# Rows for the experts as pairs of 16-bit halves, turned by two accumulating 16-bit products

**Profiler page.** How to read it: one execution, slowest core, us unless ns; L and a number is a source line. 1 busy time by engine, 2 the same in 40 slices (tenths; PEclk the granted TensorE clock), 3 DMA queues, 4 the chain that set the end, 5 groups by cost and what they waited for, 6 DMA issues and landing times. The chain is left out here.

```text
span 1107.4 us, 25286 instructions
## 1 busy us (share of the span) xinstructions
PE 934.8 (84%) x9152; PEld 701.2 (63%) x9152; DVE 823.1 (74%) x1905; ACT 682.9 (62%) x1320; POOL 495.2 (45%) x610
## 2 busy tenths in 40 slices
PE   4888999999999899995158998892499999999787
PEld 3577899888888888984035665562145555555455
DVE  4676688888888878776147767773589888987396
ACT  3576667676666666751046666662167777777586
POOL 4353444655555564654511010013777677750142
PEclk9799999999999999997579999997569999999999
DMA  8242233222222122201232332111111111110012
GB/s 188 53 106 53 72 80 80 55 53 55 55 48 58 41 60 48 63 12 45 60 91 81 118 104 76 53 30 38 52 50 54 48 50 48 46 42 18 1 22 56
DMA packets 104613, 65.39 MB, mean 59 GB/s; under 512 B 17715, under 2 KB 100116, under 8 KB 104496
## 3 DMA queue, kind: packets, MB, share of 16 engines
q1 hardware_dynamic: 88128, 45.46, 16.6%
q0 software_dynamic: 5760, 13.02, 4.1%
q10 hardware_dynamic: 10608, 5.37, 1.7%
HBM read 29.43 MB, written 18.87 MB: 44 GB/s over the span
## 5 line engine op out<-in xcount | busy, mean ns | idle before, releaser
L425 POOL TENSOR_TENSOR prob_l<-prob,prob_h 128x512 f16<-128x512 f32 x128 | 148.1, 1157 | 209.3 <-ACT prob_h L501 168.1
L1634 ACT ACTIVATE prob<-bank 128x512 f32<-128x512 f32 x256 | 148.4, 610 | 54.6 <-PE bank L1838 54.6
L1723 DVE TENSOR_REDUCE stat<-bank 128x2 f32<-128x512 f32 x256 | 164.1, 684 | 15.7 <-PE bank L1848 13.7
L498 ACT ACTIVATE prob<-bank,mask 128x512 f32<-128x512 f32 x128 | 88.1, 688 | 82.9 <-PE bank L896 79.5
L941 PE MATMUL bank<-u_out,o 128*128 128x128 f32 x1024 | 135.7, 276 | 0.0
L632 DVE TENSOR_TENSOR q<-bank,q 128x512 f16<-128x512 f32 x128 | 87.8, 688 | 60.7 <-ACT q L489 60.6
L941 PEld LDWEIGHTS bank<-u_out,o 128*128 128x128 f32 x1024 | 124.2, 192 | 1.3
L896 PE MATMUL bank<-q,xk 128*128 128x256 f16 x768 | 105.5, 274 | 5.6 <-DMA q<-m_neg 5.6
L1133 POOL DMA_DIRECT2D expert_out<-y x24 | 17.9, 745 | 180.2 <-ACT y L1200 180.2
L1266 DVE TENSOR_TENSOR hidden<-bank,gate 128x512 f32<-128x512 f32 (+1 forms) x96 | 56.3, 600 | 55.3 <-ACT gate L1183 55.1
L666 DVE TENSOR_TENSOR o<-bank,num 128x512 f32<-128x512 f32 x128 | 87.5, 683 | 8.7 <-PE bank L926 8.0
(11 more groups left out here) (231 smaller groups left out, 2522.9 us busy)
## 6 DMA issues: line engine op xcount, KB each, us to landing
comb<-xs SPq DMA_DIRECT2D x128, 64.0 KB, 2.1
comb<-rows SPq DMA_DIRECT2D x128, 64.0 KB, 2.3
slots<-zeros ACTq DMA_DIRECT2D x5, 1024.0 KB, 6.0
x_raw<-slots SPq DMA_DIRECT2D x7, 640.0 KB, 5.3
w_raw<-in_w SPq DMA_DIRECT2D x8, 512.0 KB, 3.5
expert_out<-y POOLq DMA_DIRECT2D x16, 256.0 KB, 3.3
rows<-xs SPq DMA_DIRECT2D x64, 32.0 KB
w_raw<-in_w SPq DMA_DIRECT2D x32, 64.0 KB, 3.4
```

The source lines that it names most:

```text
L425: g.tensor_tensor(prob_l[:, u % 2, :], prob[:, u % 2, :], prob_h[:, u % 2, :], ALU.subtract).then_inc(low_ready, 1)
L498: s.activation(prob[:, u % 2, :], scores[u % 2][:, :], ACT.Exp, bias=mask[:, u:u + 1], scale=SM0)
L1634: s.activation(prob[:, h % (2 * PG1), :], scores[n % 3][:, :], ACT.Exp, scale=SM1).then_inc(prob_ready, 1)
L1723: d.tensor_reduce(stat[:, j % 2, h % PG1, h // PG1, :], bank_of("max", j, h)[:, :].rearrange("p (t k) -> p t k", t=2), AX.X, ALU.max).then ...
```

**Starting point.**

| what | before |
|---|---|
| time, median of 3 runs | 1109.87 us (1106.99 to 1110.35) |
| the profiled execution: its time | 1109.05 us |
| its span in the trace | 1107.4 us |
| TensorE (PE) busy | 934.8 us, 84% |
| VectorE (DVE) busy | 823.1 us, 74% |
| ScalarE (ACT) busy | 682.9 us, 62% |
| GpSimd (POOL) busy | 495.2 us, 45% |
| mean granted TensorE clock | 0.938 of full speed |

**Task.**

```python
x = x + attention0(layernorm(x))            # 16 heads of 64, masked
# first feed-forward: 8 experts, the best 2 of each row, room for 1280 rows an expert
xf  = layernorm(x).reshape(4096, 128)
xn  = (xf - mu) / sqrt(var + 1e-5) * gamma + beta
probs = softmax(clip(xn @ Wr.T))
top_p, top_i = top_k(probs, 2)
buf = zeros(8, 1280, 128).at[expert, rank].set(xn[token])       # rank < 1280
g, u = split(einsum('ecd,efd->ecf', buf, W12))
y   = einsum('ecf,edf->ecd', silu(g) * u, W3)
out[token] += y[expert, rank] * top_p
x = x + out
x = x + attention1(layernorm(x));  x = x + ffn1(layernorm(x))
```

**Patch.**

`y` keeps one buffer. ScalarE copies its four tiles to 16-bit (`high_rows`) and GpSimd subtracts that from `y` into the low half (`low_rows`), both into `y_split`, which has two buffers. The scatter sends a row's high and low halves side by side: 256 16-bit numbers, 512 bytes as before, into `slots`, whose type changes with `zeros` and `x_raw`. In the experts each tile is turned by two 16-bit products with a 16-bit identity that add up in PSUM, instead of one 32-bit transposition. VectorE's wait ahead of `y` is for the low halves and the turn of the four tiles before, no longer for their scatter. The 16-bit identity, made at the start of attention1 until now, is made at the start of attention0. The router still turns the 32-bit `y`. The diff, cut to its core (arguments handed on are left out):

```diff
@@ attention0 @@
...
-    zeros = sb("zeros", [P, D], FP32)
+    zeros = sb("zeros", [P, 2 * D], F16)
...
-    y = sb("y", [P, 2, 4, D], FP32)
+    y, y_split = sb("y", [P, 4, D], FP32), sb("y_split", [P, 2, 4, 2, D], F16)
...
+    rows_high, rows_ready = sem("rows_high"), sem("rows_ready")
...
-    def rows_of(i):
-        return y[:, i % 2, :, :]
...
@@ attention0, GpSimd @@
+        def low_rows(i):
+            pool.wait_ge(rows_high, i + 1)
+            g.tensor_tensor(y_split[:, i % 2, :, 1, :], y[:, :, :], y_split[:, i % 2, :, 0, :], ALU.subtract
+                            ).then_inc(rows_ready, 1)
+
         def scatter(i, part):
 
             if part == 0:
                 if i == 0:
                     pool.wait_ge(slots_zeroed, 16 * (E * CAP // (P * ZERO_ROWS)))
                 pool.wait_ge(put_ready, i + 1)
+                pool.wait_ge(rows_ready, i + 1)
             t, k = part // 2, part % 2
             g.indirect_dma_start(out=slots_dram, out_offset=bass.IndirectOffsetOnAxis(ap=put[:, k, t:t + 1], axis=0),
-                                 in_=rows_of(i)[:, t, :], in_offset=None, bounds_check=E * CAP - 1,
+                                 in_=y_split[:, i % 2, t, :, :].rearrange("p l d -> p (l d)"), in_offset=None, bounds_check=E * CAP - 1,
                                  oob_is_err=False).then_inc(put_done, 16)
 
         def body(b, n, i):
...
                 if u == (4 if b == 17 else 5) and n == 1 and is_in(b, 3, 18):
                     route_scale(i - 1)
+                if u == 6 and n == 0 and is_in(b, 4, 20):
+                    low_rows(i - 2)
                 if u >= 6 and n == 1 and is_in(b, 5, 20):
                     scatter(i - 2, u - 6)
...
@@ attention0, ScalarE @@
+
+        def high_rows(i):
+            act.wait_ge(r_y, 4 * (i + 1))
+            if i >= 2:
+                act.wait_ge(put_done, 128 * (i - 1))
+            s.activation(y_split[:, i % 2, :, 0, :], y[:, :, :], ACT.Copy).then_inc(rows_high, 1)
...
                 if u == 1 and n == 0 and is_in(b, 4, 20):
+                    high_rows(i - 2)
                     copy_turned(i - 2)
...
         high_xs(0, 0)
+        s.activation(ident16[:, :], ident[:, :], ACT.Copy)
         high_x(0, 0)
...
@@ attention0, VectorE @@
         def route_rows(i):
 
             dve.wait_ge(r_scale, at(i, 1, 1))
-            if i >= 2:
-
-                dve.wait_ge(put_done, 128 * (i - 1))
+            if i:
+
+                dve.wait_ge(rows_ready, i)
+                dve.wait_ge(turned, i)
             for t, tile in enumerate(tiles_of(4 * i, 4)):
-                d.tensor_scalar(rows_of(i)[:, t, :], tile, meanvar2[:, t, 0:1], scale2[:, t:t + 1],
+                d.tensor_scalar(y[:, t, :], tile, meanvar2[:, t, 0:1], scale2[:, t:t + 1],
                                 ALU.subtract, ALU.mult).then_inc(r_y, 1)
...
@@ attention0, TensorE @@
-                last = t.transpose(route[:, P * k:P * k + P], rows_of(i)[:, k, :], ident[:, :])
+                last = t.transpose(route[:, P * k:P * k + P], y[:, k, :], ident[:, :])
...
@@ experts, TensorE @@
             for i in range(width // P):
-                last = t.transpose(turn[par][:, P * i:P * i + P], x_raw[:, n, at_ // P + i, :], ident[:, :])
+                out, rows = turn[par][:, P * i:P * i + P], x_raw[:, n, at_ // P + i, :]
+                t.matmul(out, rows[:, 0:D], ident16[:, :], start=True, stop=False)
+                last = t.matmul(out, rows[:, D:2 * D], ident16[:, :], start=False, stop=True)
             last.then_inc(turned, 1)
...
@@ attention1 @@
-    ident16 = sb("ident16", [P, P], F16)
...
-        s.activation(ident16[:, :], ident[:, :], ACT.Copy).then_inc(w_high, 1)
...
@@ layers @@
-    slots_dram = nc.dram_tensor("slots", (E * CAP, D), FP32, kind="Internal").ap()
+    slots_dram = nc.dram_tensor("slots", (E * CAP, 2 * D), F16, kind="Internal").ap()
...
-        x_raw = whole.enter_context(nc.sbuf_tensor("x_raw3", [P, 2, CAP // P, D], FP32))
+        ident16 = whole.enter_context(nc.sbuf_tensor("ident16", [P, P], F16))
+        x_raw = whole.enter_context(nc.sbuf_tensor("x_raw3", [P, 2, CAP // P, 2 * D], F16))
...
```

More of the change, by code:

```diff
@@ L108, with attention0 @@
 UNITS = 8
-def attention0(nc, ctx, X, ident, slots_dram, x_in, w_q, w_k, w_v, w_o,
+def attention0(nc, ctx, X, ident, ident16, slots_dram, x_in, w_q, w_k, w_v, w_o,
                w_r, gamma, beta, gamma_in, beta_in, weight, take, ahead, first_slots, weights_high, weights_low):
@@ L568, in body @@
                     act.dma_start(slots_dram[b * per:b * per + per, :].rearrange("(p r) d -> p r d", p=P),
-                                  zeros[:, :].unsqueeze(1).to_broadcast([P, ZERO_ROWS, D])).then_inc(slots_zeroed, 16)
+                                  zeros[:, :].unsqueeze(1).to_broadcast([P, ZERO_ROWS, 2 * D])).then_inc(slots_zeroed, 16)
             if is_in(b, -1, B - 2):
@@ L1055, with experts @@
 NF = F // P
-def experts(nc, ctx, ident, x_raw, first_loaded, fetch, slots_dram, out_dram, w12_raw, w3_raw, w_loaded, w12, w3, w_high, w_low, w12_in, w3_in,
+def experts(nc, ctx, ident16, x_raw, first_loaded, fetch, slots_dram, out_dram, w12_raw, w3_raw, w_loaded, w12, w3, w_high, w_low, w12_in, w3_in,
             gamma, beta, constants, ahead):
@@ L1434, in attention1_constants, with attention1 @@
     g.memset(va[:, :, :, :, DH1:DH1 + 1], 1.0)
-def attention1(nc, ctx, X, ident, rows, fetch, fetched, weight, minus_half, qk, va, fresh,
+def attention1(nc, ctx, X, ident, ident16, rows, fetch, fetched, weight, minus_half, qk, va, fresh,
                w_raw, w_last, wo, bo, loaded, weights_high, weights_low, x_parts):
@@ L1741, in _ @@
                         ALU.subtract).then_inc(centred, 1)
-        dve.wait_ge(w_high, 2)
+        dve.wait_ge(w_high, 1)
         d.scalar_tensor_tensor(w[:, 1, :, :], w_raw[:, :, :], WS, w[:, 0, :, :],
@@ L2188, in layers @@
         with ExitStack() as ctx:
-            attention0(nc, ctx, X, ident, slots_dram, x_in, w_q, w_k, w_v, w_o,
+            attention0(nc, ctx, X, ident, ident16, slots_dram, x_in, w_q, w_k, w_v, w_o,
                        w_r, gamma_row, beta_row, gamma, beta, weight, take,
@@ L2240, in layers @@
         with ExitStack() as ctx:
-            experts(nc, ctx, ident, x_raw, first_loaded, fetch, slots_dram, y_dram, w12_raw, w3_raw, w_loaded, w12_split, w3_split, w_high, w_low,
+            experts(nc, ctx, ident16, x_raw, first_loaded, fetch, slots_dram, y_dram, w12_raw, w3_raw, w_loaded, w12_split, w3_split, w_high, w_low,
                     w12, w3, gamma_row, beta_row, constants,
@@ L2244, in layers @@
         with ExitStack() as ctx:
-            attention1(nc, ctx, X, ident, rows, fetch, fetched, weight, *constants, w_raw1, w_lasts1, wo1, bo1, loaded1,
+            attention1(nc, ctx, X, ident, ident16, rows, fetch, fetched, weight, *constants, w_raw1, w_lasts1, wo1, bo1, loaded1,
                        second_high, second_low, x_parts)
```

**Predicted.** TensorE was taken to pace attention0, and a loop through TensorE, ScalarE and VectorE the experts. About 1109.9 - 0.7 (gain) + 1.2 (leak from copies and subtractions) = 1110.4 us, range 1105.5 to 1115.5 us.

**Outcome.** Slower: a run takes 0.78% more time than it did.

The changed kernel takes 1117.94 us (median of 7 runs, 1113.82 to 1121.41) against 1109.87 us of the kernel before, a ratio of 1.0078 with a 95% interval of 1.0055 to 1.0102: slower by 8 us, above the range that was given. Timed once more beside the kernel before, in a later session, the ratio was 1.0057 (1.0035 to 1.0078). The profiled execution took 1116.12 us, its span is 1114.5 us.

A forecast was written before the change was run, and what follows sets the result against it.

The forecast's parts named there:

- room on GpSimd: In attention0, GpSimd's 1.6 us idle per unit takes each 1.16 us subtraction; with the copy, 0.1 to 0.2 us leaks through.
- The copy on ScalarE: In attention0, eight copies of at most 0.69 us fit ScalarE's 0.65 us idle per unit, sharing the 0.1 to 0.2 us leak.
- The way to slower that the prediction named: Each ScalarE copy, queued ahead of the numerator's copy, holds up TensorE 0.69 us, eight times: 1115.5 us; slower by over 0.3%: 0.18.
- The gain: Experts' two 16-bit products replace one 32-bit transposition, saving 0.7 us; perhaps 0.4 us at stage starts; expected 0.5 to 1 us.
- the last subtraction stayed hidden: At attention0's end, the last subtraction, queued behind the scatter, ends near 529.1, before the slots at 529.92; the chain keeps its length.

**Why the prediction was wrong.**

**The main cause.** The change adds a 1.16 us subtraction on GpSimd to every second period of attention0, right behind another one of 1.17 us, at the moment when VectorE norms the next batch's rows out of SBUF. That norm, two instructions of 0.60 us together, took 1.63 us before the change and 2.73 us after it, its second instruction getting through only when GpSimd's last one had ended, and TensorE waited 1.46 us for it instead of 0.35 us. With the subtraction left out and the low halves zero the kernel took 1110.8 us, against 1116.9 us on the same chip for the kernel before with only the copies and subtractions added, and an undisturbed pair of periods 58.80 us instead of 59.93 us. Five of the eight subtractions meet a norm. TensorE's waits for the norm grew by 5.3 us over them, from 8.3 to 13.6 us, and a sixth subtraction, which delays a conversion, cost 0.2 us: together about 5.5 of the 8.0 us that the attention stage lost.

**The mechanism.** The Trainium skill, page "SBUF — State Buffer", section "Who interferes with whom", says that VectorE and GpSimd share one pair of ports, that a `tensor_scalar`, copy or conversion of VectorE in a two-port mode takes it, that a VectorE instruction with two inputs in SBUF contends with a GpSimd instruction that reads SBUF, and that the second to issue is blocked until the first has finished. The traces agree: the norm (a `tensor_scalar` from SBUF) was held for one, two or three subtractions of GpSimd, its longest instruction taking 1.37, 2.48 and 3.58 us; a conversion of 0.18 us took up to 1.51 us and a 0.19 us subtraction with both inputs in SBUF 1.09 us, while a `tensor_reduce` or a multiplication out of PSUM took its usual 0.68 us beside GpSimd's work. In which mode the norm ran no trace shows, only that it was held.

**The step that failed: room on GpSimd.** The prediction took 209.3 us of idle time over 128 units, 1.6 us each, as room for 1.16 us of work and let 0.1 to 0.2 us leak through for copy and subtraction together, 1.2 us in all. GpSimd did have the room: the low halves of the probabilities that it makes for TensorE were not late, and TensorE's wait for them stayed at 0.6 us. The price was paid by VectorE, whose held norm the sum did not contain. It measured 1.1 us per pair of periods for the subtraction, in five pairs. The trace of the kernel before could have told: the norm's 32 instructions there have a median of 0.34 us and a maximum of 1.37 us, already held behind one subtraction.

**The copy on ScalarE.** It was put among the same 0.1 to 0.2 us. It measured 59.93 - 59.54 = 0.39 us a pair, and 58.80 - 58.44 = 0.36 us from the other side, and the first of the six that count 0.3 us: some 2.2 us in all. Right in direction, short by a factor of two or more. The prediction had taken ScalarE's idle time as 0.65 us per unit, on average; the copy stands where ScalarE works without a gap for some 6 us, and what follows came 0.37 us later. The way to slower that the prediction named, each copy holding up TensorE for all of 0.69 us, is this one: it exists at half its size and is the smaller part of the loss.

**The gain.** It was forecast at 0.5 to 1 us, since a 32-bit product (0.119 us) becomes two of 0.055 us. The pace is as forecast: the two products follow each other at 0.05 to 0.06 us. The gain itself is not shown. From the first to the last product of the experts it is 207.9 us in the kernel before and 208.4 us in the one with only the copies and subtractions added, both with 32-bit transpositions; it is 207.3 and 207.8 us in the two profiles of the changed kernel, but 208.0 to 209.1 us in the four profiles of its variants with one step moved or left out, which have the same 16-bit products. So a gain of 1 us is lost in the differences between executions.

**What was right.** At the close of attention0 the last subtraction stayed hidden: 3.14 us from the last scatter before it to the slots, 3.13 us before the change.

**Sum as it should have been.** 1109.9 + 5.5 + 2.2 = 1117.6 us, with at most 1 us less for a gain in the experts; measured 1117.94 us, and 1116.76 us in a second timing, where the kernel before took 1108.85 us. The agreement is no closer than that: the medians of the same kernel differ by over 1 us.

**What stays open.** With the subtraction moved three units earlier the norm's pair went back to 1.63 us, and the middle of the stage lost nothing by the subtraction in two traces (eight periods 235.3 us against 239.7), while the end lost 1.0 us to a held conversion in one trace and 2.2 us in the other, 1.2 us of it at a granted clock of 0.57. By these traces 3 to 4 us should come back. The median fell by 2.1 us beside the changed kernel on the same chip, 1114.62 against 1116.76 us, with intervals of about 2 us on each ratio to the kernel before: the recovery is shown by the traces and not by the times. The spread of that kernel is 10 us, and what its other executions met was not seen.

**What to carry to other kernels.**

Before work is put on GpSimd, look in the trace at which VectorE instructions run at that moment: those that convert, scale or copy from SBUF, or read two operands there, stop until GpSimd is done, and idle time of GpSimd says nothing about it. The sign is a group whose maximum is far above its median, in a row whose total counts as busy time; compare the longest with the shortest, not the waits. Two GpSimd instructions queued back to back are one long one for the VectorE instruction behind them, and moving them helps only where nothing on VectorE that matters can be held. Count the periods in which the held instruction exists at all before a cost per period is multiplied.

**What the runs showed of the hardware.**

A VectorE instruction that is held is shown as longer, not as waiting: VectorE's busy time rose by 5.4 us for the same 1905 instructions. And an instruction already held behind one GpSimd instruction is not let in between it and the next: with one, two and three of them queued without a gap the longest norm instruction took 1.37, 2.48 and 3.58 us, 1.10 to 1.11 us for each more.

A longer wait of TensorE can cost more than its length. With the subtraction made twice in place TensorE waited 2.55 to 2.56 us for the norm in each of four periods; in three of them its granted clock then fell to the lower level (0.50 between 301.87 and 303.40 us, where full speed is 2.4 GHz and the lower level 1.2 GHz), and the stretch was 1.2 to 1.5 us longer than the fourth. After the 1.46 us waits of the changed kernel the clock stayed at full speed.
